# Conv block with pre-activation on 8 cores: residuals and group statistics of some samples moved to ScalarE, with new engine orders

## The chip, the cores and the metric

The kernel runs on the 8 cores of one Trainium2 chip. Each core computes 8 of the 64 samples on its own; nothing passes between cores. The metric is the time of the slowest core in microseconds (us), as the median of several executions. One more execution is recorded with a profile, on which all rows below rest.

## What is computed

The reference, cut to what matters (N = 64, C = 128, T·V = 1600, 8 heads of 16 channels, 32 groups of 4 channels):

```python
def _gn(v, G=32, eps=1e-5):          # mean and variance over a group's 4 channels and 1600 positions
    return ((g - m) / sqrt(s + eps))
def _L0_conv_ref(x, Wa, ba, Wp, bp, temp, denom_bias):
    res = x
    w = einsum('nctv,oc->notv', x, Wa) + ba
    w_sq = w * w
    denom = maximum(cumsum(w_sq), 1e-12)              # along the 1600 positions
    w_normed = w_sq / denom + denom_bias
    Pi = softmax(sum(w_normed, over a head's channels) * temp)
    dots = cumsum(w_sq * Pi) / (cumsum(Pi) + 1e-08)
    y = -(w * Pi) / (1.0 + dots)
    return relu(einsum(y, Wp) + bp + res)
x = x + _L0_conv_ref(_gn(x), Wa, ba, Wp, bp, temp, denom_bias)
```

## The kernel before

A sample lies in SBUF as 128 channels by 1600 positions in f32. All eight samples are loaded at the start. Each passes through the same steps, as halves of 800 or quarters of 400 columns, and the samples follow each other as a pipeline over five engines. Semaphores order the steps, and the order of each engine's queue is written out by hand in `ORDER` (lines 50 to 112): a word such as `wide.3.1` names a step, its sample and its piece, and an engine takes its words strictly in turn. There is no planner at run time. A step that has to wait holds up all that stands behind it on its engine; that holds for SP too, which issues all DMAs.

The steps that the prediction speaks of, by engine:

- **VectorE.** `stats.n` (line 841): four `bn_stats` of 400 columns and one `bn_aggr`, giving mean and variance of each channel. `mr.g` (line 852): mean times inverse deviation of a group of samples. `cum` (line 857) is the running sum of the squares, a scan of 800 columns; `ratio` (line 871) multiplies squares and reciprocal; `max`, `maxh`, `ebias` (lines 877 to 891) find the exponent's bias; `d` and `lnu` (lines 893 to 910) make the running sum of the softmax; `a` (line 912) and `scan` (line 920) the weighted running sum; `final` (line 937) the last maximum for samples 6 and 7, which adds the bias and x.
- **ScalarE.** `devsq`, `rstd`, `biasw` (lines 634 to 654) turn the statistics into scale and bias. `sq` and `cw` (lines 660 to 673) take w and its square out of PSUM; `lnc`, `expc` (lines 675 to 682) form the reciprocal of the running sum; `exph` (line 684) the exponents; `chs`, `lnd` small columns; `lng` (line 704) writes a logarithm into PSUM and `expg` (line 717) takes its exponential out; `relu` (line 736) ends samples 0 to 5. `res` (line 724) can write the residual into PSUM, for samples not in `RES_ON_PE`; before the change there are none.
- **TensorE.** `mean`, `var`, `bias` (lines 465 to 489) finish the statistics over the groups; `wide` (line 491) is the first large product; `heads`, `rowmax`, `sums` (lines 506 to 535); `erow` and `urow` (lines 562 to 591) spread rows over the channels; `resp` (line 600) multiplies x by a diagonal matrix into the output's PSUM bank, and `proj` (line 612) adds the product with Wp in the same bank. Both take a sample in four pieces of 400 columns, which alternate between two banks (`z_at`, line 285); a piece has to be taken out by `relu` or `final` before the next one goes into its bank (`wait_out_unit`, line 348). `fill` is a product of zeros with no result.
- **GpSimd.** `resid` (line 790) makes the diagonal matrices for `resp`; `erest`, `elo`, `urest`, `ulo` (lines 802 to 820) split rows in bf16 parts; `y` (line 822) multiplies w by the weights, in pieces of 800, for sample 7 of 400; `addx` (line 827) adds x to the result of samples 0 to 5.
- **SP.** `oute` and `outu` send the parts of a sample's rows to DRAM, `stacke` and `stacku` fetch them back in another layout (samples 1 to 6), `store` sends a finished sample out and `storeh` a quarter of sample 7.

The statistics are reduced in groups `STATS` of one or two samples (line 29), so `mean.3` needs samples 4 and 5, and `mean.4` samples 6 and 7.

Of the kernel before, what the change touches and what calls it, by code (L numbers as in the profile page):

```python
# [36 lines left out]
RES_ON_PE = [0, 1, 2, 3, 4, 5, 6, 7]  # L37
QUARTERED = [7]
OUT_QUARTERED = [0, 1, 2, 3, 4, 5, 6, 7]
E_FROM = 5  # L40
# [11 lines left out]
        fill.2.1 fill.2 fill.2 mean.0 var.0 fill.2.1 wide.0.0 bias.0 mean.1 var.1 wide.0.1 bias.1 wide.1.0  # L52
        mean.2 fill.2.1 var.2 wide.1.1 bias.2 heads.0 wide.2.0 mean.3 rowmax.0 wide.2.1 var.3 sums.0 bias.3
        wide.3.0 erow.0.0 heads.1 wide.3.1 erow.0.1 rowmax.1 mean.4 var.4 wide.4.0 sums.1 urow.0.0 bias.4
        wide.4.1 urow.0.1 heads.2 wide.5.0 erow.1.0 rowmax.2 resp.0.0 proj.0.0 resp.0.1 erow.1.1 wide.5.1
        sums.2 proj.0.1 resp.0.2 heads.3 urow.1.0 proj.0.2 rowmax.3 wide.6.0 resp.0.3 urow.1.1 sums.3
        proj.0.3 erow.2.0 resp.1.0 proj.1.0 erow.2.1 heads.4 resp.1.1 rowmax.4 wide.6.1 resp.1.2 sums.4
        urow.2.0 proj.1.1 wide.7.0 urow.2.1 proj.1.2 resp.1.3 erow.3.0 heads.5 proj.1.3 resp.2.0 rowmax.5
        erow.3.1 proj.2.0 wide.7.1 resp.2.1 sums.5 urow.3.0 proj.2.1 resp.2.2 proj.2.2 resp.2.3 urow.3.1
        heads.6 erow.4.0 rowmax.6 resp.3.0 proj.2.3 proj.3.0 erow.4.1 sums.6 resp.3.1 proj.3.1 resp.3.2  # L60
        urow.4.0 resp.3.3 proj.3.2 proj.3.3 urow.4.1 erow.5.0 heads.7 resp.4.0 proj.4.0 erow.5.1 resp.4.1
        proj.4.1 rowmax.7 urow.5.0 resp.4.2 resp.4.3 proj.4.2 proj.4.3 urow.5.1 erow.6.0 resp.5.0 proj.5.0
        sums.7 resp.5.1 erow.6.1 proj.5.1 resp.5.2 urow.6.0 proj.5.2 resp.5.3 proj.5.3 resp.6.0 urow.6.1
        erow.7.0 resp.6.1 proj.6.0 proj.6.1 erow.7.1 erow.7.2 resp.6.2 proj.6.2 urow.7.0 resp.6.3 proj.6.3
        erow.7.3 urow.7.1 resp.7.0 urow.7.2 proj.7.0 resp.7.1 proj.7.1 urow.7.3 resp.7.2 resp.7.3 proj.7.2
        proj.7.3
    """,
    "ACT": """
        devsq.0 rstd.0 scalewa.0 biasw.0 sq.0.0 devsq.1 cw.0.0 rstd.1 sq.0.1 scalewa.1 cw.0.1 lnc.0.0
        biasw.1 expc.0.0 lnc.0.1 sq.1.0 devsq.2 cw.1.0 rstd.2 expc.0.1 cw.1.1 sq.1.1 biasw.2 sq.2.0 devsq.3  # L70
# [1 line left out]
        cw.3.1 devsq.4 sq.3.1 rstd.4 exph.1 lng.0.0 sq.4.0 chs.1 cw.4.0 expg.0.0 lnd.1 lng.0.1 sq.4.1
        biasw.4 cw.4.1 expg.0.1 lnc.3 cw.5.0 expc.3 sq.5.0 relu.0.0 exph.2 lnc.4 chs.2 sq.5.1 relu.0.1 lnd.2
        cw.5.1 lng.1.0 expc.4 expg.1.0 relu.0.2 lng.1.1 exph.3 expg.1.1 sq.6.0 chs.3 cw.6.0 lnd.3 lnc.5
        relu.0.3 expc.5 relu.1.0 lng.2.0 exph.4 sq.6.1 cw.6.1 chs.4 expg.2.0 lng.2.1 relu.1.1 lnd.4 expg.2.1
        relu.1.2 cw.7.0 lnc.6 sq.7.0 expc.6 relu.1.3 exph.5 lng.3.0 sq.7.1 chs.5 relu.2.0 expg.3.0 relu.2.1
# [8 lines left out]
        max.1 scan.0.0 maxh.1 a.0.1 ebias.1 cum.3.0 mr.4 scan.0.1 d.1 ratio.2 lnu.1 cum.3.1 cum.4.0 max.2
        cum.4.1 maxh.2 a.1.0 ebias.2 ratio.3 scan.1.0 d.2 a.1.1 lnu.2 scan.1.1 max.3 cum.5.0 maxh.3 ebias.3
        ratio.4 cum.5.1 d.3 a.2.0 lnu.3 scan.2.0 max.4 a.2.1 maxh.4 ebias.4 ratio.5 scan.2.1 d.4 cum.6.0
        lnu.4 cum.6.1 a.3.0 max.5 scan.3.0 maxh.5 a.3.1 ebias.5 cum.7.0 scan.3.1 d.5 ratio.6 lnu.5 cum.7.1
        max.6 a.4.0 maxh.6 ebias.6 scan.4.0 a.4.1 d.6 scan.4.1 ratio.7.0 ratio.7.1 lnu.6 a.5.0 scan.5.0
# [921 lines left out]
```

## Time and profile before

| | us |
|---|---|
| median of three runs | 152.08 (151.91 to 152.32) |
| the profiled execution, its own time | 152.34 |
| its span on the slowest core, 1, from the first to the last instruction | 150.8 |
| busy on that core: TensorE, VectorE, ScalarE, GpSimd | 126.7, 121.3, 102.7, 82.2 |

The span is what the rows show; what lies around it (152.34 - 150.8 = 1.5) does not depend on the order of the steps. Times in the rows count from the span's start. Busy time of an engine adds up its instructions; the ends of matmuls are modelled. In the rows PE is TensorE, PEld its loading of weights, DVE VectorE, ACT ScalarE and POOL GpSimd. A remark in brackets at a row's end gives the idle time ahead of it on its engine and what ended it.

### The profile page before, as it was taken

Reading aid. Unit: us, or ns where it says so; the run is one execution under the profiler, and the core shown is the slowest. Engines: PE = TensorE matmul, PEld = TensorE weight load, DVE = VectorE, ACT = ScalarE, POOL = GpSimd, SP = SyncE. Lnnn points to the kernel's source line nnn. Section 1 sums busy time; section 2 is a strip of 40 time slices with the busy share of each in tenths; the row PEclk is TensorE's granted clock in tenths of the full one; section 3 lists DMA queues with packets and bytes.
Section 4 is the critical chain, followed back from the end, with each engine's and each line's share of the span. In section 5 each row is a group of like instructions: output and inputs, shape, how many; then the busy total and the mean of one; then the engine's idle time right before and its main releaser. Section 6 shows DMA issues by size and latency. Waiting matters only on the chain.

```text
span 150.8 us, 3441 instructions; the slowest of 8 cores (147.6 to 150.8 us)
## 1 busy us (share of the span) xinstructions
PE 126.7 (84%) x973; PEld 82.8 (55%) x973; DVE 121.3 (80%) x157; ACT 102.7 (68%) x167; POOL 82.2 (54%) x106
## 2 busy tenths in 40 slices
...
GB/s 84 235 311 290 327 357 324 58 7 0 2 0 4 0 41 58 15 17 78 59 29 29 98 53 43 98 74 47 183 128 69 65 208 421 68 215 7 20 406 228
...
## 3 DMA queue, kind: packets, MB, share of 16 engines
...
q8 instruction: 8, 0.13, 0.4%
...
HBM read 9.33 MB, written 8.40 MB: 118 GB/s over the span
## 4 chain that ended last, share of the span: by engine, by line
PE 52%; DVE 16%; issue 14%; ACT 9%; DMA 4%; DVEq 1%; ACTq 0%; SPq 0%
PE w_unit L502 13%; PE out_unit L609 10%; PE out_unit L618 10%; DVE g L927 5%; PE scan_unit L553 5%; DMA x<-in_x 4%; PE scan_unit L542 3%; DVE cum L866 3%; PE out_unit L442 2%; PE head_ps L519 2%; DVE bn L847 2%; ACT g L667 2%; DVE cum L874 2%; ACT cum L682 2%; PE head_ps L442 1%
## 5 line engine op out<-in xcount | busy, mean ns | idle before, releaser
L502 PE MATMUL w_unit<-x,wa_scaled 128*128 128x512 f32 (+1 forms) x64 | 31.9, 631 | 5.3 <-ACT w L673 3.7
L825 POOL TENSOR_TENSOR w<-w,r 128x800 f32<-128x800 f32 (+1 forms) x17 | 31.7, 1867 | 6.7 <-ACT r L722 6.7
L609 PE MATMUL out_unit<-x,residual 128*128 128x400 f32 x64 | 27.4, 514 | 0.0
L618 PE MATMUL out_unit<-w,wp_neg 128*128 128x400 f32 x64 | 26.7, 511 | 0.2 <-POOL w L825 0.2
L502 PEld LDWEIGHTS w_unit<-x,wa_scaled 128*128 128x128 f32 x64 | 13.4, 230 | 17.6 <-issue 17.2
L847 DVE BATCH_NORM_STATS2 bn<-x 128x6 f32<-128x400 f32 x32 | 16.1, 563 | 8.4 <-DMA x<-in_x 8.3
L830 POOL TENSOR_TENSOR w<-w,x 128x800 f32<-128x800 f32 x12 | 22.6, 1884 | 0.1
L714 ACT ACTIVATE scan_unit<-g,s_chan 128x800 f32<-128x800 f32 (+1 forms) x18 | 15.5, 860 | 5.8 <-DVE g L927 5.0
L667 ACT ACTIVATE g<-w_unit,bias_w 128x800 f32<-128x800 f32 x16 | 14.8, 925 | 6.2 <-PE w_unit L502 6.0
L722 ACT ACTIVATE r<-scan_unit 128x800 f32<-128x800 f32 (+1 forms) x18 | 13.8, 766 | 7.5 <-PE scan_unit L553 5.4
L927 DVE TENSOR_TENSOR_SCAN g<-g,spare_ps 128x800 f32<-128x800 f32 (+1 forms) x10 | 16.2, 1623 | 1.0 <-DVE g L917 0.9
L673 ACT ACTIVATE w<-w_unit,bias_w 128x800 f32<-128x800 f32 x16 | 14.9, 930 | 1.8 <-PE w_unit L502 1.8
L741 ACT ACTIVATE w<-out_unit,bias_o 128x400 f32<-128x400 f32 x24 | 14.1, 591 | 2.6 <-PE out_unit L618 2.6
L866 DVE TENSOR_TENSOR_SCAN cum<-g,cum,spare_ps 128x800 f32<-128x800 f32 x8 | 15.0, 1878 | 0.8 <-ACT g L667 0.8
L866 DVE TENSOR_TENSOR_SCAN cum<-g,spare_ps 128x800 f32<-128x800 f32 x8 | 14.5, 1812 | 1.1 <-ACT g L667 1.1
L874 DVE SCALAR_TENSOR_TENSOR cum<-cum,g 128x1600 f32<-128x1600 f32 (+2 forms) x10 | 14.7, 1475 | 0.8 <-ACT cum L682 0.8
L618 PEld LDWEIGHTS out_unit<-w,wp_neg 128*128 128x128 f32 x64 | 11.2, 190 | 6.7 <-issue 0.8
L927 DVE TENSOR_TENSOR_SCAN g<-g,s_chan,spare_ps 128x800 f32<-128x800 f32 (+1 forms) x8 | 14.2, 1773 | 0.5 <-DVE g L917 0.5
L678 ACT ACTIVATE cum<-cum,ln_floor 128x1600 f32<-128x1600 f32 (+2 forms) x10 | 13.7, 1372 | 0.2 <-DVE cum L866 0.2
L609 PEld LDWEIGHTS out_unit<-x,residual 128*128 128x128 f32 x64 | 10.7, 190 | 4.7 <-issue 1.4
L682 ACT ACTIVATE cum<-cum 128x1600 f32<-128x1600 f32 (+2 forms) x10 | 12.7, 1271 | 0.1
L917 DVE SCALAR_TENSOR_TENSOR g<-g,scan_unit 128x800 f32<-128x800 f32 x10 | 9.7, 973 | 1.3 <-PE scan_unit L553 1.2
...
## 6 DMA issues: line engine op xcount, KB each, us to landing
...
```

What stands on the lines that cost most here:

```text
L502: mm = nc.tensor.matmul(w_unit[:, lo:hi], wa_scaled[n][:, :], xt[n][:, h * HALF + lo:h * HALF + hi], start=True, stop=True)
L609: nc.tensor.matmul(z_at(n, c)[:, lo:hi], residual[n][:, :], xt[n][:, at + lo:at + hi], start=True, stop=False, skip_group_check=True)
L618: mm = nc.tensor.matmul(z_at(n, c)[:, lo:hi], wp_neg[:, :], wt[n][:, at + lo:at + hi], start=False, stop=True, skip_group_check=True)
L667: act.activation(half(gt[n], h), w_unit[:, 0:HALF], ACT.Square, bias=bias_w[:, n:n + 1]).then_inc(wsq_done, 1)
L682: act.activation(cut(cum[n], h), cut(cum[n], h), ACT.Exp, scale=-1.0).then_inc(rcum_done, halves(h))
L714: act.activation(in_unit(scan_unit, n, c), by_quarter(gt[n], n, c), ACT.Ln, scale=s_chan[:, n, 0:1]).then_inc(lng_done, 1)
L825: pool.tensor_tensor(chunk(wt[n], n, c), chunk(wt[n], n, c), chunk(rt[n], n, c), ALU.mult).then_inc(y_pool, 1)
L830: pool.tensor_tensor(chunk(wt[n], n, c), chunk(wt[n], n, c), chunk(xt[n], n, c), ALU.add).then_inc(x_added, 1)
L847: piece = dve.bn_stats(bn[:, n, q, :], xt[n][:, q * QUARTER:(q + 1) * QUARTER])
L866: dve.tensor_tensor_scan(half(cum[n], h), half(gt[n], h), unused(HALF) if n in CUM_BESIDE_PSUM else half(gt[n], h), cum[n][:, HALF - 1:HAL ...
L874: dve.scalar_tensor_tensor(out=cut(cum[n], h), in0=cut(cum[n], h), scalar=RATIO_MAX, in1=cut(gt[n], h), op0=ALU.min, op1=ALU.mult).then_in ...
L927: dve.tensor_tensor_scan(gt[n][:, lo:hi], gt[n][:, lo:hi], unused(hi - lo) if n in SCAN_BESIDE_PSUM else gt[n][:, lo:hi], gt[n][:, lo - 1: ...
```

## The change

The residual of samples 5 to 7 is written into PSUM by `res` on ScalarE (scale and bias applied to x), and `proj` adds to it there; the products `resp` and the matrices `resid` of these samples go, and their `relu` and `final` no longer add the bias. For samples 4 and 6, VectorE's `stats` goes. ScalarE makes two passes over x in its place, `statsum` (sum of differences from the first column) and `statsq` (sum of their squares), each with an accumulated output, and GpSimd's `statfin` forms mean and variance from the two sums in four instructions on single columns. All five orders are written anew.

```diff
-RES_ON_PE = [0, 1, 2, 3, 4, 5, 6, 7]
+RES_ON_PE = [0, 1, 2, 3, 4]
 QUARTERED = [7]
 OUT_QUARTERED = [0, 1, 2, 3, 4, 5, 6, 7]
+STATS_ON_ACT = [4, 6]
...
-                pe.wait_ge(mv_done, hi)
+                pe.wait_ge(mv_done, sum(i < hi for i in STATS_ON_DVE))
+                if any(i < hi for i in STATS_ON_ACT):
+                    pe.wait_ge(shift_done, 4 * sum(i < hi for i in STATS_ON_ACT))
...
+            def sum_of_x(n):
+                act.wait_ge(x_loaded[n], 16)
+                act.activation(wt[n][:, :], xt[n][:, :], ACT.Identity, bias=xt[n][:, 0:1], scale=-1.0,
+                               accum_out=shift_sum[:, n:n + 1]).then_inc(sum_done, 1)
+            def sum_of_squares(n):
+                act.wait_ge(sum_done, STATS_ON_ACT.index(n) + 1)
+                act.activation(wt[n][:, :], xt[n][:, :], ACT.Square, bias=xt[n][:, 0:1], scale=-1.0,
+                               accum_out=shift_sq[:, n:n + 1]).then_inc(sq_sum_done, 1)
...
+            def shifted_stats(n):
+                i = STATS_ON_ACT.index(n)
+                pool.wait_ge(sum_done, i + 1)
+                pool.tensor_scalar(shift_mean[:, n:n + 1], shift_sum[:, n:n + 1], 1.0 / TV, 1.0, ALU.mult,
+                                   ALU.mult).then_inc(shift_done, 1)
+                pool.wait_ge(shift_done, 4 * i + 1)
+                pool.tensor_tensor(mean_var[:, n, 0:1], xt[n][:, 0:1], shift_mean[:, n:n + 1],
+                                   ALU.subtract).then_inc(shift_done, 1)
+                pool.tensor_tensor(shift_mean[:, n:n + 1], shift_mean[:, n:n + 1], shift_mean[:, n:n + 1],
+                                   ALU.mult).then_inc(shift_done, 1)
+                pool.wait_ge(sq_sum_done, i + 1)
+                pool.wait_ge(shift_done, 4 * i + 3)
+                pool.tensor_scalar(mean_var[:, n, 1:2], shift_sq[:, n:n + 1], 1.0 / TV, shift_mean[:, n:n + 1], ALU.mult,
+                                   ALU.subtract).then_inc(shift_done, 1)
...
-                dve.wait_ge(bn_done, n + 1)
+                dve.wait_ge(bn_done, STATS_ON_DVE.index(n) + 1)
```

The orders, cut to the parts that the prediction speaks of (lines that are left out are marked):

```diff
     "PE": """
+        fill.2.1 fill.2 fillh.0.2 mean.0 var.0 fill.2.1 bias.0 wide.0.0 mean.1 var.1 fill.2.1 wide.0.1
+        fillh.0.2 bias.1 wide.1.0 mean.2 var.2 wide.1.1 bias.2 heads.0 wide.2.0 rowmax.0 mean.3 var.3 sums.0
+        erow.0.0 wide.2.1 erow.0.1 bias.3 wide.3.0 heads.1 fill.2.1 rowmax.1 wide.3.1 mean.4 sums.1 urow.0.0
...
+        resp.3.2 sums.6 urow.4.0 resp.3.3 proj.3.2 proj.3.3 urow.4.1 erow.5.0 resp.4.0 heads.7 erow.5.1
+        proj.4.0 resp.4.1 proj.4.1 urow.5.0 resp.4.2 proj.4.2 resp.4.3 rowmax.7 urow.5.1 erow.6.0 proj.4.3
+        proj.5.0 sums.7 erow.6.1 proj.5.1 urow.6.0 proj.5.2 urow.6.1 erow.7.0 erow.7.1 proj.5.3 erow.7.2
+        proj.6.0 erow.7.3 proj.6.1 urow.7.0 urow.7.1 proj.6.2 proj.6.3 urow.7.2 proj.7.0 urow.7.3 proj.7.1
+        proj.7.2 proj.7.3
     "ACT": """
+        devsq.0 rstd.0 scalewa.0 biasw.0 sq.0.0 devsq.1 cw.0.0 rstd.1 lnc.0.0 scalewa.1 expc.0.0 cw.0.1
+        sq.0.1 biasw.1 statsum.4 sq.1.0 devsq.2 cw.1.0 lnc.0.1 rstd.2 expc.0.1 sq.1.1 cw.1.1 biasw.2
+        statsq.4 statsum.6 devsq.3 sq.2.0 exph.0 cw.2.0 lnc.1 rstd.3 chs.0 expc.1 cw.2.1 sq.2.1 lnd.0
+        statsq.6 biasw.3 sq.3.0 lnc.2 cw.3.0 expc.2 exph.1 lng.0.0 devsq.4 sq.3.1 chs.1 cw.3.1 expg.0.0
...
+        lnd.6 relu.3.3 expg.4.1 lng.5.0 relu.4.0 relu.4.1 expg.5.0 lng.5.1 relu.4.2 res.5.0 expg.5.1 exph.7
+        relu.4.3 relu.5.0 res.5.1 chs.7 lng.6.0 res.5.2 relu.5.1 expg.6.0 lng.6.1 res.5.3 lnd.7 expg.6.1
+        relu.5.2 res.6.0 relu.5.3 res.6.1 lng.7.0 lng.7.1 res.6.2 expg.7.0 res.6.3 expg.7.1 lng.7.2 res.7.0
+        lng.7.3 res.7.1 expg.7.2 res.7.2 expg.7.3 res.7.3
     "DVE": """
+        stats.0 mr.0 stats.1 cum.0.0 stats.2 mr.1 stats.3 cum.0.1 ratio.0.0 stats.5 mr.2 ratio.0.1 cum.1.0
+        max.0 cum.1.1 maxh.0 ebias.0 stats.7 cum.2.0 a.0.0 mr.3 d.0 ratio.1 lnu.0 cum.2.1 a.0.1 max.1
+        scan.0.0 maxh.1 ebias.1 cum.3.0 scan.0.1 d.1 ratio.2 lnu.1 mr.4 cum.3.1 max.2 maxh.2 ebias.2 cum.4.0
+        cum.4.1 d.2 ratio.3 lnu.2 a.1.0 scan.1.0 max.3 a.1.1 maxh.3 ebias.3 scan.1.1 cum.5.0 d.3 ratio.4
...
+        maxh.6 scan.4.0 ebias.6 a.4.1 scan.4.1 ratio.7.0 ratio.7.1 d.6 lnu.6 a.5.0 scan.5.0 a.5.1 max.7
+        scan.5.1 maxh.7 ebias.7 a.6.0 scan.6.0 a.6.1 scan.6.1 d.7 lnu.7 a.7.0 a.7.1 scan.7.0 scan.7.1
+        final.6.0 a.7.2 a.7.3 final.6.1 scan.7.2 final.6.2 scan.7.3 final.6.3 final.7.0 final.7.1 y.7.3
         final.7.2 final.7.3
     "POOL": """
+        sel.0 sel.1 resid.0 rstd1.0 sel.2 const.0 biaso.0 sel.3 biaso.1 scalewa.2 biaso.2 resid.1 statfin.4
+        erest.0 elo.0 scalewa.3 scalewa.4 rstd1.1 minus.0 urest.0 statfin.6 minus.1 ulo.0 erest.1 biaso.3
...
+        elo.5 minus.5 y.3.0 urest.5 addx.2.0 y.3.1 minus.6 addx.2.1 ulo.5 erest.6 elo.6 y.4.0 urest.6 y.4.1
+        addx.3.0 ulo.6 addx.3.1 y.5.0 minus.7 addx.4.0 erest.7 y.5.1 addx.4.1 elo.7 y.6.0 urest.7 y.6.1
+        ulo.7 addx.5.0 y.7.0 y.7.1 addx.5.1 y.7.2
     "SP": """
+        outu.1.0 oute.1.0 oute.1.1 oute.1.2 outu.1.1 stacke.1 outu.1.2 stacku.1 outu.2.0 oute.2.0 outu.2.1
...
+        oute.6.1 outu.6.0 oute.6.2 outu.6.1 stacke.6 outu.6.2 stacku.6 store.3 store.4 store.5 store.6
```

The kernel's functions `res`, `proj`, `relu` and `final` already distinguish by `RES_ON_PE` and are not edited.

## Rows read from the trace of the kernel before

**Rows 1.** the spans of all cores, with the mean granted clock of TensorE

```profile
core 0: 148.5 us, clock 0.981
...
core 1: 150.8 us, clock 0.965
```

**Rows 2.** stretches of core 1: length, busy PE, PEld, DVE, ACT, POOL, clock, DMA

```profile
30.00:40.00 10.00, 7.22 (x63) 5.01 (x61) 9.79 (x19) 7.63 (x15) 2.22 (x7) 1.00 0.01 2
40.00:50.00 10.00, 9.17 (x98) 6.83 (x98) 8.73 (x13) 8.11 (x11) 3.72 (x8) 0.83 0.01 2
50.00:60.00 10.00, 9.59 (x67) 7.41 (x68) 9.33 (x12) 7.11 (x13) 3.36 (x10) 0.66 0.13 35
60.00:110.00 50.00, 46.40 (x419) 29.71 (x415) 48.31 (x52) 47.73 (x75) 37.78 (x43) 1.00 0.25 66
112.00:146.00 34.00, 32.87 (x275) 21.23 (x274) 25.47 (x32) 17.98 (x32) 27.34 (x22) 1.00 0.41 154
```

**Rows 3.** the timeline of VectorE, cores 1, 0 and 1: start, length, instruction

```profile
110.22 1.87 DVE L874 SCALAR_TENSOR_TENSOR cum<-cum,g 128x799 f32<-128x799 f32 x2
...
108.06 1.87 DVE L874 SCALAR_TENSOR_TENSOR cum<-cum,g 128x799 f32<-128x799 f32 x2
...
144.68 1.31 DVE L943 SCALAR_TENSOR_TENSOR w<-out_unit,bias_o,x 128x400 f32<-128x400 f32 x2 [0.84 <-PE out_unit L618]
```

**Rows 4.** the last stretch of core 0, same columns as rows 2

```profile
110.00:144.00 34.00, 32.61 (x275) 21.23 (x274) 25.10 (x31) 17.79 (x31) 27.18 (x22) 1.00 0.41 156
```

**Rows 5.** the timeline of GpSimd on core 1, products, additions and short passes

```profile
125.71 1.89 POOL L830 TENSOR_TENSOR w<-w,x 128x800 f32<-128x800 f32 x1
...
127.55 0.35 POOL L810 TENSOR_TENSOR parts_e<-parts_e 128x100 f32<-128x100 f32 x1
...
140.39 1.88 POOL L830 TENSOR_TENSOR w<-w,x 128x800 f32<-128x800 f32 x1
```

**Rows 6.** line 609 alone in the last stretch: length, busy PE and PEld, clock

```profile
112.00:146.00 34.00, 13.63 (x32) 5.28 (x32) 1.00 0.41 154
```

**Rows 7.** the timeline of ScalarE on core 1, forms that price the change

```profile
36.16 1.64 ACT L678 ACTIVATE cum<-cum,ln_floor 128x1600 f32<-128x1600 f32 x1
...
38.04 0.19 ACT L693 ACTIVATION_READ_ACCUMULATOR parts_e<-head_ps,ebias 128x1 f32 x1
...
113.09 0.84 ACT L722 ACTIVATE r<-scan_unit 128x800 f32<-128x800 f32 x1 [0.44 <-PE scan_unit L542]
...
120.92 1.11 ACT L741 ACTIVATE w<-out_unit,bias_o 128x400 f32<-128x400 f32 x2
...
133.01 0.60 ACT L714 ACTIVATE scan_unit<-g,s_chan 128x400 f32<-128x400 f32 x1 [1.67 <-DVE g L927]
```

**Rows 8.** the timeline of VectorE on core 1: bias, statistics of 6, a scan

```profile
37.51 0.20 DVE L889 SCALAR_TENSOR_TENSOR ebias<-top,c_row 128x1 f32<-128x1 f32 x1
...
37.62 2.00 DVE L847 BATCH_NORM_STATS2 bn<-x 128x6 f32<-128x400 f32 x4
...
39.73 0.26 DVE L850 BATCH_NORM_AGGREGATE mean_var<-bn 128x2 f32<-128x24 f32 x1
...
53.28 1.87 DVE L927 TENSOR_TENSOR_SCAN g<-g,spare_ps 128x800 f32<-128x800 f32 x1
```

**Rows 9.** the timeline of ScalarE on core 1, its idle time after 25 us

```profile
27.17 0.93 ACT L667 ACTIVATE g<-w_unit,bias_w 128x800 f32<-128x800 f32 x1 [0.58 <-PE w_unit L502]
...
34.47 0.93 ACT L667 ACTIVATE g<-w_unit,bias_w 128x800 f32<-128x800 f32 x1 [1.78 <-PE w_unit L502]
...
43.41 0.93 ACT L673 ACTIVATE w<-w_unit,bias_w 128x800 f32<-128x800 f32 x1 [1.34 <-PE w_unit L502]
```

**Rows 10.** the timeline of SP on core 1, first parts of exponents and sums

```profile
52.20 1.88 SPq L390 DMA_DIRECT2D bounce<-parts_e  x3
...
58.24 6.60 SPq L409 DMA_DIRECT2D bounce<-parts_u  x3
```

More of the change, by code:

```diff
@@ L51 @@
     "PE": """
[L52 to L66, printed above, removed]
+        fill.2.1 fill.2 fillh.0.2 mean.0 var.0 fill.2.1 bias.0 wide.0.0 mean.1 var.1 fill.2.1 wide.0.1
@@ new lines @@
+        fillh.0.2 bias.1 wide.1.0 mean.2 var.2 wide.1.1 bias.2 heads.0 wide.2.0 rowmax.0 mean.3 var.3 sums.0
+        erow.0.0 wide.2.1 erow.0.1 bias.3 wide.3.0 heads.1 fill.2.1 rowmax.1 wide.3.1 mean.4 sums.1 urow.0.0
+        var.4 wide.4.0 heads.2 bias.4 rowmax.2 wide.4.1 urow.0.1 sums.2 resp.0.0 proj.0.0 resp.0.1 proj.0.1
+        erow.1.0 wide.5.0 heads.3 erow.1.1 resp.0.2 rowmax.3 wide.5.1 proj.0.2 urow.1.0 sums.3 resp.0.3
+        wide.6.0 proj.0.3 urow.1.1 heads.4 resp.1.0 rowmax.4 proj.1.0 erow.2.0 resp.1.1 wide.6.1 erow.2.1
@@ new lines @@
+        proj.1.1 resp.1.2 sums.4 proj.1.2 resp.1.3 urow.2.0 proj.1.3 wide.7.0 resp.2.0 urow.2.1 resp.2.1
+        heads.5 erow.3.0 proj.2.0 rowmax.5 proj.2.1 erow.3.1 wide.7.1 resp.2.3 sums.5 urow.3.0 resp.2.2
+        proj.2.2 proj.2.3 urow.3.1 heads.6 erow.4.0 rowmax.6 resp.3.0 erow.4.1 proj.3.0 resp.3.1 proj.3.1
+        resp.3.2 sums.6 urow.4.0 resp.3.3 proj.3.2 proj.3.3 urow.4.1 erow.5.0 resp.4.0 heads.7 erow.5.1
+        proj.4.0 resp.4.1 proj.4.1 urow.5.0 resp.4.2 proj.4.2 resp.4.3 rowmax.7 urow.5.1 erow.6.0 proj.4.3
@@ L72 @@
[L72 to L76, printed above, removed]
@@ L85 @@
[L85 to L89, printed above, removed]
@@ new lines @@
+        cum.4.1 d.2 ratio.3 lnu.2 a.1.0 scan.1.0 max.3 a.1.1 maxh.3 ebias.3 scan.1.1 cum.5.0 d.3 ratio.4
+        lnu.3 cum.5.1 max.4 cum.6.0 maxh.4 a.2.0 ebias.4 scan.2.0 a.2.1 scan.2.1 d.4 ratio.5 lnu.4 cum.6.1
+        cum.7.0 max.5 a.3.0 maxh.5 scan.3.0 ebias.5 a.3.1 scan.3.1 d.5 ratio.6 lnu.5 cum.7.1 max.6 a.4.0
+        maxh.6 scan.4.0 ebias.6 a.4.1 scan.4.1 ratio.7.0 ratio.7.1 d.6 lnu.6 a.5.0 scan.5.0 a.5.1 max.7
+        scan.5.1 maxh.7 ebias.7 a.6.0 scan.6.0 a.6.1 scan.6.1 d.7 lnu.7 a.7.0 a.7.1 scan.7.0 scan.7.1
```

44 lines of the change are left out of this document (18 added, 26 removed).

## The prediction, before the change was run

> **What bounds the kernel now.** I first read the spans of the cores, of which the slowest, core 1 with 150.8 us, sets the time. Cores 1 and 0 differ by 2.3 us [rows 1]. Next come the busy times by stretch on core 1. From 60 to 110 us VectorE is busy 48.31 of 50 and ScalarE 47.73; from 112 to 146 TensorE is busy 32.87 of 34, GpSimd 27.34, VectorE 25.47, ScalarE 17.98 [rows 2]. So there are two stages: in the first VectorE sets the pace with ScalarE right behind it, in the second TensorE. The seam is where VectorE ends the last ratio (sample 7), which I call T0: 112.0 on core 1 and 109.85 on core 0 [rows 3]. The last VectorE instruction ends at 146.0 on core 1, 34.0 after its T0; the same stretch on core 0 holds 32.61 us of TensorE [rows 4], so the second stage is alike on both, and what separates the cores lies in the first. There core 1 had a granted clock of 0.66 in 50 to 60 us and 0.83 in the stretch before it [rows 2]. The end is 8.5 us after GpSimd finishes the last addition of sample 5 at 142.27, since the stores of 5 and 6 and the quarters of 7 queue behind it [rows 1, 5], and 4.8 after VectorE's last instruction.
>
> **The last stage (from T0).** Removed: the residual products of samples 5 to 7, 24 of the 32 matmuls of line 609 in this stretch, which take 13.63 us [rows 6]: 24/32 x 13.63 = 10.2 us. TensorE is left with 32.87 - 10.2 = 22.7. Added: 12 ScalarE writes of 128x400 into PSUM. The nearest row is the logarithm of sample 7, same shape and direction, 0.60; two queued ReLUs take 1.11, so 0.55 each where they overlap [rows 7]. These are the bounds, 6.6 to 7.2 in all; I take 6.6, since they are queued among others. ScalarE then has 17.98 + 6.6 = 24.6. GpSimd keeps 27.3 and becomes the fullest engine. VectorE's finals of 6 and 7 lose an operand; I cost that at nothing, since VectorE idles there (34 - 25.47).
>
> So I laid GpSimd's new queue against T0. Its upper half of sample 4 (y.4.1) waits for expg.4.1, whose place behind T0 stays, 113.93 - 112.0 = 1.9 [rows 7], and so ends at T0 + 3.8. Then come nine passes of 128x800 (additions of 3 and 4 and the first of 5, products of 5 and 6), 1.84 apart as queued rows show (125.71 to 127.55), 16.6; six short passes of at most 0.35, 2.1; y.7.0 and y.7.1 at half of 1.88, with 0.2 of waits; and the last addition of 5, 1.88: T0 + 26.5 [rows 5]. y.7.2 waits for expg.7.2. ScalarE takes that behind res.7.1, which waits for final.6.3; VectorE, with its 25.47 of work and few gaps, ends final.6.3 near T0 + 25.9, so 0.55 and 0.5 later it is T0 + 27.0, and y.7.2 ends at T0 + 28.1. A product (13.63/16 = 0.85), two finals (1.31 for two) [rows 3, 6] and handoffs of 0.1 end at T0 + 30.4. Today this is T0 + 34.0: **3.6 us less**. The other limit agrees: the last addition of sample 5 ends at T0 + 26.5 and not at T0 + 30.3, and 8.5 us of stores follow either way. Bounds: VectorE's own queue without a gap would end at about T0 + 27 (25.47 and the last chain's waits), but then the stores hold the end, so I bound the gain at 4.6, a microsecond more; from below 1.0, where waits fill what was freed.
>
> **The first stage (until T0).** VectorE sheds the statistics of samples 4 and 6: 2 x (2.00 + 0.26) = 4.5 us [rows 8]. ScalarE takes four passes of 128x1600. The logarithm of that shape takes 1.64, and reading an accumulator 0.19, partly beside other work [rows 7]: 6.6 to 7.3, I take 7.0. GpSimd gets eight short instructions, at most 0.35 each [rows 5], and sheds three residual matrices; it is busy under 4 of 10 until 60 us [rows 2], which hides them. If not, mean.3 on TensorE comes late by at most 1.4.
>
> What VectorE gains: the first exponent's bias (ebias.0, done at 37.71 now) moves ahead of stats.5 (2.26) and cum.2.0 (1.87) and behind cum.1.0 (1.87): 2.3 earlier. From there to the end of scan.0.1 (55.15 now) stats.6 goes (2.26) and cum.2.0 comes in: 0.4 more, **2.7 in all** [rows 8]. The rest of the 4.5 is lost at the start, where stats.2 now stands behind cum.0.0.
>
> What ScalarE allows: the passes can use gaps of 0.58, 1.78 and 1.34 us [rows 9], 3.7 of 7.0, so ScalarE is 3.3 late. It can win back the idle 2.3 of 60 to 110 us, and what it idled in 50 to 60, 2.9 on this core [rows 2]; of that, 2.1 stands for the lower clock, as the cores' T0 differ by so much [rows 3], and may come again, so 0.8. With some 0.5 from the earlier start of sample 0 (its bias product now stands ahead of the first wide product) this leaves 2.3 + 0.8 + 0.5 - 3.3 = 0.3. Between 0.3 by ScalarE and 2.7 by VectorE I take **1.0**, near ScalarE's, since the later of two full engines decides. Below 0.3 the bound is a loss of 2.5, the 7.0 added less the 4.5 removed.
>
> That same price bears on a rule. VectorE takes 2.26 us for a sample's statistics and ScalarE, at half of 7.0, 3.5 [rows 7, 8]. The Trainium skill (ScalarE: Activation LUTs, Rules for kernel authors) says to use VectorE and not ScalarE for sums and products. By the rule the first stage would lose those 2.5 and the total gain would be 3.6 - 2.5 = 1.1; by the gaps in the rows it gains 1.0.
>
> **Orders, edits with one answer.** SP now sends outu.1.0 ahead of oute.1.0, so the three parts and the stack of exponents of sample 1 wait for lnu.1. Today oute.1.0 goes at 52.20 and outu.1.0 at 58.24 [rows 10], so they come up to 6.0 - 2.7 = 3.3 later. Their reader a.1.0 is moved as well, behind d.2, ratio.3 and lnu.2 and both halves of cum.4 (3.7 for the scans alone): covered; without that, 3.3. The stores that move ahead of parts on SP wait for additions that GpSimd does ahead of those parts: nothing. More fills on TensorE lie in gaps at the start: nothing; uncovered, they add to the first 25 us what they last, and D takes that in.
>
> **The sum.** 3.6 + 1.0 = 4.6. The profiled execution took 152.34 us (span 150.8 and 1.5 around it), so 147.7; the median of the runs is 0.26 lower, so **147.5**.
>
> **The rivals.**
> A. VectorE alone paces the first stage (its 48.31 of 50 speaks for it, ScalarE's 47.73 against): 2.7 there and 4.6 behind: 152.08 - 7.3 = 144.8.
> B. ScalarE's queue blocks the end: res.6.3 waits for final.6.1 ahead of expg.7.1, and res.7.2 for final.7.0 ahead of expg.7.3. If four such residuals (0.55) fall into the last chain, 2.2 goes back: 149.7. For: two PSUM banks carry all twelve chunks. Against: ScalarE has 9 us idle in 34.
> C. TensorE's clock falls in the last stage. Today it stood at 1.00, the 2.4 GHz level, from 60 us on, with 46.40 of 50 busy; it fell after a stretch with 7.22 of 10 busy [rows 2]. With 22.7 in 30 the new stage lies nearer to the second. A fall costs the 2.1 that core 1 shows against core 0 at T0 [rows 3], or all of the 3.6: 149.6 to 151.1. The Trainium skill (TensorE: Matmul & The Clock Gate, the part on the clock gate) says that the half clock is the default and activity lifts it, which no row of the end of this kernel shows yet.
> D. Slower: the passes find no gap. statsum.4 stands ahead of sq.1.0, statsq.4 and statsum.6 ahead of devsq.3 and sq.2.0, statsq.6 ahead of sq.3.0, and TensorE's next wide product waits for those copies, as the idle time of rows 9 does, so VectorE runs dry. All 7.0 less 2.3 regained delays T0 by 4.7: 152.08 - 3.6 + 4.7 = 153.2. It decides once T0 slips by over 3.6.
>
> **How the numbers follow.** Chances: forecast 0.42 (146 to 149), A 0.18, B 0.14, C 0.12, D 0.14. About 0.3% (0.46 us) is what a measurement can tell from no change. Faster: the forecast, A, B and most of C, 0.82. D gives slower, 0.13; the edges of C and D give 0.05 within. The range leaves out D and the fastest twentieth: 144.2 to 151.1.
>
> **What would show it.** Right: TensorE at some 23 us between T0 and VectorE's last instruction, that stretch near 30.4, GpSimd nearly gapless in it, T0 near 111 on the slowest core, ScalarE without idle time from 25 us on. Wrong: VectorE waiting for ScalarE's squares before 50 us (D), a granted clock under 1.00 past T0 (C), ScalarE's expg.7 late behind residuals (B), T0 before 109.5 on the slowest core (A).

## The result: slower, and where the time went

The changed kernel takes 157.62 us (median of 4 runs, 156.44 to 159.97) against 152.0 before: a ratio of 1.0343, 95% interval 1.0301 to 1.0385. It is 5.6 us slower by these medians, where 4.6 us less had been forecast, and outside the range. Some executions, here the one of 159.97, run in a second, slower state, and all ratios leave them out, which is why 157.62 over 152.0 is a little more than 1.0343.

I read its profile in the order of [rows 1 to 4]. First the spans of the cores, of which the quickest and the slowest stand here, and then the stretches of core 5, one in the first stage and the last stage from T0 on (columns as in rows 2):

```profile
core 5: 150.0 us, clock 0.955
...
core 7: 156.5 us, clock 0.920
```

```profile
60.00:110.00 50.00, 45.62 (x375) 28.85 (x373) 47.41 (x47) 45.36 (x69) 33.16 (x38) 0.97 0.35 88
114.03:145.87 31.84, 26.67 (x251) 16.32 (x250) 24.38 (x32) 24.71 (x44) 27.25 (x22) 1.00 0.36 130
```

What differs between two such kernels is easiest seen at two marks on VectorE that both have: the end of scan.0.1 and T0, the end of the last ratio. Cutting each core's time there gives three parts (worked out from VectorE's timelines and the spans):

| kernel, core | until scan.0.1 | scan.0.1 to T0 | T0 to VectorE's end | from there to the end |
|---|---|---|---|---|
| before, 0 | 55.0 | 54.9 | 33.8 | 4.8 |
| before, 1 (slowest) | 55.2 | 56.9 | 33.9 | 4.8 |
| after, 5 (quickest) | 53.2 | **60.8** | 31.8 | 4.1 |
| after, 7 (slowest) | 54.3 | **63.4** | **34.9** | 3.9 |

The first and the last part came out as forecast in sign: until scan.0.1 it takes 1.1 us less by the medians of the eight cores (54.8 and 53.6), and behind T0 2.1 us less on core 5. The loss is in the second part, 5.9 us between the quickest rows and 6.5 between the slowest, where VectorE has the same work in both kernels but for two short steps (mr.4 comes in, d.6 goes). On core 7 the gain of the last stage is missing too.

What took VectorE so long there is seen in its timeline and GpSimd's, side by side, on core 7:

```profile
74.96 3.42 DVE L909 SCALAR_TENSOR_TENSOR cum<-cum,g 128x1600 f32<-128x1600 f32 x1
78.31 0.30 DVE L944 SCALAR_TENSOR_TENSOR parts_u<-D,minus_ebias,head_ps 128x100 f32<-128x100 f32 x1
78.53 1.87 DVE L901 TENSOR_TENSOR_SCAN cum<-g,cum,spare_ps 128x800 f32<-128x800 f32 x1
...
99.22 1.63 DVE L924 SCALAR_TENSOR_TENSOR ebias<-top,c_row 128x1 f32<-128x1 f32 x1
```

```profile
74.82 1.88 POOL L859 TENSOR_TENSOR w<-w,r 128x800 f32<-128x800 f32 x1 [2.13 <-ACT r L740]
76.66 3.46 POOL L864 TENSOR_TENSOR w<-w,x 128x800 f32<-128x800 f32 x1
...
97.10 3.72 POOL L864 TENSOR_TENSOR w<-w,x 128x800 f32<-128x800 f32 x2
```

Read them by their ends. GpSimd's product starts at 74.82 and ends at 76.7. The ratio of sample 4 starts while it runs, and ends at 78.4, 1.7 us after that, which is about its length alone (1.80, below). GpSimd's next pass starts at 76.66 and ends at 80.1, 1.7 us after the ratio. Each waits until the other's whole instruction has ended, though no semaphore is between them (below: the exclusion). The profile counts the wait as busy time and shows no idle time ahead of it. At 99.22 an instruction on one column, 0.20 long in [rows 8], lasts until GpSimd's second addition ends (97.10 + 3.72). Both VectorE instructions have two operands in SBUF (cum and g; top and c_row). The scans, whose unused operand lies in PSUM (spare_ps), keep their 1.8 to 1.9 beside the same passes, as the one at 78.53 does. In the kernel before, the ratios sum to 14.7 us on core 1 and in this one to 16.4 on core 5.

The Trainium skill (SBUF — State Buffer, Who interferes with whom) states that a VectorE instruction with two SBUF inputs and a GpSimd instruction that reads SBUF contend, and that the one that started first holds the other up for its whole length. The rows agree with it.

On TensorE of core 7 the delay goes on: heads.5 waits for the instruction that VectorE starts at 78.31.

```profile
78.97 0.89 PE L526 MATMUL head_ps<-cum,headw 128*32 128x100 f32 x32 [2.27 <-DVE parts_u L944]
...
130.00:140.00 10.00, 7.00 (x56) 4.68 (x54) 6.47 (x8) 6.96 (x13) 8.74 (x9) 0.74 0.37 153
```

After 2.27 us of idle time the granted clock of 80 to 90 us is 0.83 on this core; the second line, a stretch of the last stage, shows 0.74. Core 1 has the same wait of 2.27, and its clock stays at 1.00.

### The profile page after: what moved, and what is told of

It reads as the page before. It is cut to its first block, busy times and chain, and to the rows that moved or that the text cites. A ratio compares the mean times of both kernels' runs of the same rounds, so it can differ in the third digit from the quotient of the medians.

```text
span 156.5 us, 3429 instructions; the slowest of 8 cores (150.0 to 156.5 us)
## 1 busy us (share of the span) xinstructions
PE 124.1 (79%) x953; PEld 78.5 (50%) x953; DVE 120.6 (77%) x147; ACT 115.5 (74%) x187; POOL 80.6 (51%) x111
## 4 chain that ended last, share of the span: by engine, by line
PE 34%; issue 16%; DMA 15%; ACT 12%; DVE 12%; POOL 4%; SPq 2%; POOLq 1%; DVEq 0%; ACTq 0%
PE w_unit L509 9%; PE out_unit L625 8%; DMA bounce<-parts_e 5%; DMA stack_e<-bounce 5%; DMA x<-in_x 4%; PE scan_unit L549 3%; DVE cum L901 3%; PE out_unit L616 3%; DVE g L952 2%; PE w_unit L560 2%; PE head_ps L526 2%; DMA bounce<-parts_u 2%; PE scan_unit L560 2%; ACT g L685 2%; ACT cum L700 2%
## 5 line engine op out<-in xcount | busy, mean ns | idle before, releaser
L859 POOL TENSOR_TENSOR w<-w,r 128x800 f32<-128x800 f32 (+1 forms) x17 | 31.7, 1869 | 12.9 <-ACT r L740 12.9
L509 PE MATMUL w_unit<-x,wa_scaled 128*128 128x512 f32 (+1 forms) x64 | 30.1, 601 | 3.5 <-ACT g L685 2.0
L625 PE MATMUL out_unit<-w,wp_neg 128*128 128x400 f32 x64 | 30.8, 575 | 1.5 <-POOL w L859 0.6
L864 POOL TENSOR_TENSOR w<-w,x 128x800 f32<-128x800 f32 x12 | 24.1, 2015 | 0.0
L509 PEld LDWEIGHTS w_unit<-x,wa_scaled 128*128 128x128 f32 x64 | 12.9, 220 | 15.1 <-issue 14.4
L616 PE MATMUL out_unit<-x,residual 128*128 128x400 f32 x40 | 18.2, 538 | 0.1
L909 DVE SCALAR_TENSOR_TENSOR cum<-cum,g 128x1600 f32<-128x1600 f32 (+2 forms) x10 | 16.5, 1654 | 0.6 <-ACT cum L700 0.6
L882 DVE BATCH_NORM_STATS2 bn<-x 128x6 f32<-128x400 f32 x24 | 12.1, 562 | 4.7 <-DMA x<-in_x 4.7
L625 PEld LDWEIGHTS out_unit<-w,wp_neg 128*128 128x128 f32 x64 | 11.7, 210 | 7.3 <-issue 4.5
L759 ACT ACTIVATE w<-out_unit,bias_o 128x400 f32<-128x400 f32 x20 | 11.5, 593 | 2.0 <-PE out_unit L625 2.0
L788 POOL TENSOR_TENSOR sel_all<-mats,onehot 128x512 bf16<-128x512 f32 x4 | 4.1, 1039 | 16.0 <-DMA onehot<-in_onehot 16.0
## 6 DMA issues: line engine op xcount, KB each, us to landing
x<-in_x SPq DMA_DIRECT2D x7, 800.0 KB, 14.7
```

What stands on the lines that cost most here:

```text
L509: mm = nc.tensor.matmul(w_unit[:, lo:hi], wa_scaled[n][:, :], xt[n][:, h * HALF + lo:h * HALF + hi], start=True, stop=True)
L616: nc.tensor.matmul(z_at(n, c)[:, lo:hi], residual[n][:, :], xt[n][:, at + lo:at + hi], start=True, stop=False, skip_group_check=True)
L625: mm = nc.tensor.matmul(z_at(n, c)[:, lo:hi], wp_neg[:, :], wt[n][:, at + lo:at + hi], start=False, stop=True, skip_group_check=True)
L859: pool.tensor_tensor(chunk(wt[n], n, c), chunk(wt[n], n, c), chunk(rt[n], n, c), ALU.mult).then_inc(y_pool, 1)
L864: pool.tensor_tensor(chunk(wt[n], n, c), chunk(wt[n], n, c), chunk(xt[n], n, c), ALU.add).then_inc(x_added, 1)
L909: dve.scalar_tensor_tensor(out=cut(cum[n], h), in0=cut(cum[n], h), scalar=RATIO_MAX, in1=cut(gt[n], h), op0=ALU.min, op1=ALU.mult).then_in ...
```

## The experiments

Theory 1: the new orders put instructions with two SBUF operands beside GpSimd's passes; the two moves themselves are sound. Theory 2 (rival D of the prediction): ScalarE's statistics passes delay the first stage. Theory 3 (rival C): TensorE's clock falls in the last stage. All ratios are to the kernel before, measured beside it on the same chip, with the 95% interval; differences in us between two kernels are worked out from their ratios, times 152.

**Each part alone.** b_res and b_stats keep before's orders and make one move each (the new words are put where the changed kernel has them, as nearly as that order allows); a_orders has the new orders and neither move.

```diff
 b_res     -RES_ON_PE = [0, 1, 2, 3, 4, 5, 6, 7]
           +RES_ON_PE = [0, 1, 2, 3, 4]
 b_stats   +STATS_ON_ACT = [4, 6]
 a_orders (against the changed kernel)
           -RES_ON_PE = [0, 1, 2, 3, 4]
           +RES_ON_PE = [0, 1, 2, 3, 4, 5, 6, 7]
           -STATS_ON_ACT = [4, 6]
           +STATS_ON_ACT = []
```

> Before's orders, with the residuals of samples 5 to 7 alone moved to ScalarE. Theory 1 (the new orders make VectorE and GpSimd hold each other up, the moves themselves are sound): the stretch from T0 to VectorE's last instruction falls from 34.0 to about 31.8 us, T0 stays at 110 to 112, the time is 149.5 to 150.5. Theory 2 (ScalarE's statistics passes delay the first stage): the same, since this kernel has none of them. Theory 3 (with less work TensorE's clock falls in the last stage, and that is the loss): a granted clock under 0.9 somewhere behind T0 on most cores and a stretch of 34 us or more, 152 to 154.

Measured: 155.46 us, ratio 1.0154 (1.0092 to 1.0216), more than any of the theories gave. scan.0.1 to T0 is 54.9 to 56.9 as before, but behind T0 it takes 35.9 to 39.0, longer than with the products. The clock fell under 0.9 in some stretch of 10 us there on six cores, as theory 3 has it; but on cores 0 and 7 it stood at 1.00, and 36.2 and 36.9 us pass all the same. The groups of lines on TensorE of core 6, from 108 to 147 us, tell why (busy, mean ns, idle time ahead):

```profile
L625 PE MATMUL out_unit<-w,wp_neg 128*128 128x400 f32 x36 | 16.3, 559 | 3.9 <-ACT out_unit L751 3.9
```

TensorE's projections wait 3.9 us for the residuals in ScalarE's queue. None of the three theories had this wait: it is rival B, in the old orders. The move needs an order made for it.

> Before's orders, with the statistics of samples 4 and 6 alone moved to ScalarE. Theory 1 (new orders cause the collisions): T0 within 1 us of before, time 151 to 153, ratio's instructions at 14.7 us in sum as before. Theory 2 (the four passes of 7 us on ScalarE delay the first stage): T0 later by 3 to 5 us, time 155 to 157. Theory 3 (clock behind T0): no change, 152, since TensorE's work of the last stage is as before.

Measured: 157.89 us, ratio 1.0241 (1.0119 to 1.0363). On cores 4 to 7, scan.0.1 to T0 is 55.0 to 57.0 and the ratios sum to 14.7, as theory 1 has it; but scan.0.1 ends at 57.3 to 58.8 (53.2 to 55.0 before), as theory 2 has it. VectorE's d.0 waits 3.56 us in this timeline of core 6 for ScalarE, whose own timeline has two passes ahead of the exponent:

```profile
43.77 0.42 DVE L934 TENSOR_TENSOR_SCAN D<-parts_e,head_ps 128x100 f32<-128x100 f32 x1 [3.56 <-ACT s_chan L717]
```

```profile
33.95 1.64 ACT L650 ACTIVATE w<-x 128x1600 f32<-128x1600 f32 x1
...
35.56 1.63 ACT L645 ACTIVATE w<-x 128x1600 f32<-128x1600 f32 x1
```

> The changed kernel's orders with neither move: residual products back on TensorE, statistics back on VectorE. Theory 1 (the orders themselves cause the loss): the stretch from the end of scan.0.1 to T0 stays 4 us or more above before's 55 to 57, the time is 155 to 160. Theory 2 (the statistics passes): the loss is gone, 151 to 153. Theory 3 (the clock falls because the products went): the stretch behind T0 is back at 34.0 at a clock of 1.00, and the time is about 2 us under the changed kernel's.

Measured: 160.21 us, ratio 1.0447 (1.0370 to 1.0524). scan.0.1 to T0 is 61.7 to 62.6 with neither move, and ratio.4 takes 3.42 on every core: theory 1. Behind T0 the clock is at 1.00 on all cores, as theory 3 has it, but the time is not 2 us under the changed kernel's. The orders alone cost at least as much as the whole change.

**The exclusion, taken away.** a_ebias copies c_row into one column of PSUM and reads it there; a_eb_guard in addition lets GpSimd's y.1.0 wait for ratio.4.

```diff
+                    dve.tensor_copy(spare_ps[:, 4:5], c_row[:, :]).then_inc(c_copied, 1)
...
                 dve.scalar_tensor_tensor(out=ebias[:, n:n + 1], in0=top[:, n:n + 1], scalar=c_row[:, :],
-                                         in1=c_row[:, :], op0=ALU.add, op1=ALU.subtract,
+                                         in1=spare_ps[:, 4:5], op0=ALU.add, op1=ALU.subtract,
...
                 pool.wait_ge(rg_done, count(n, c))
+                if (n, c) == (1, 0):
+                    pool.wait_ge(ratio_done, upto(4, 1))
```

> The changed kernel, but the exponent's bias takes its constant column from PSUM, so that it has one operand in SBUF in place of two. Theory 1 (a VectorE instruction with two operands in SBUF and a GpSimd pass exclude each other): every bias instruction of 128x1 takes 0.2 us in place of up to 1.9; ratio.4 still takes 3.4; the time falls by 1.5 to 4 us, to 153.6 to 156. If the long bias instructions are only the profile's way to show a wait that would be there anyway, or if the operand's place does not matter: some of them still take 0.6 us or more, and the time is 157.6 within 0.5.

Measured: 154.71 us, ratio 1.0060 (1.0011 to 1.0109), against 1.0343 with the operand in SBUF: 4.3 us less, a little more than the 1.5 to 4 expected. All eight bias instructions take 0.19 to 0.22 now; ratio.4 stays at 3.4, and scan.0.1 to T0 is at 58.4 to 60.2.

> The kernel a_ebias, in which in addition GpSimd's y.1.0 waits for VectorE's ratio.4. Theory 1 (the two exclude each other): ratio.4 takes 1.8 us in place of 3.4, and the addition behind y.1.0 takes 1.9 in place of 3.46; scan.0.1 to T0 is 1.6 us shorter than in a_ebias (58.4 to 60.2 there), at 56.8 to 58.6, and the time 0.8 to 1.8 under a_ebias. If ratio.4 waits for something else that ends at that time: it stays at 3.4, and the time is the same or worse.

Measured: 151.79 us, ratio 0.9917 (0.9861 to 0.9972), 0.8% less than before and 2.2 us less than a_ebias, again a little more than expected. scan.0.1 to T0 is 56.9 to 57.3 on all cores. The same stretch on VectorE and GpSimd of core 4:

```profile
72.86 1.80 DVE L912 SCALAR_TENSOR_TENSOR cum<-cum,g 128x1600 f32<-128x1600 f32 x1
```

```profile
74.87 1.89 POOL L862 TENSOR_TENSOR w<-w,r 128x800 f32<-128x800 f32 x1 [4.34 <-DVE cum L912]
76.71 1.88 POOL L867 TENSOR_TENSOR w<-w,x 128x800 f32<-128x800 f32 x1
```

GpSimd waits 4.34 us in place of 2.13, but its second pass takes 1.88 in place of 3.46: with both passes 8.1 and 7.5, so it loses 0.6, and VectorE wins 1.6. The granted clock is 1.00 from 50 to 120 us on all cores.

**The exclusion, added.** b_scan_sbuf is the kernel before, with the unused operand of the scans of samples 3 and 4 in SBUF.

```diff
-SCAN_BESIDE_PSUM = [0, 1, 2, 3, 4, 5, 6, 7]
+SCAN_BESIDE_PSUM = [0, 1, 2, 5, 6, 7]
```

> The kernel before, but the scans of samples 3 and 4 read their unused second operand from SBUF in place of PSUM: the same work with two SBUF operands. Theory 1: most of these four scans (1.87 us alone) and of the GpSimd passes beside them take up to 3.5 us each, T0 comes 2 to 6 us later, time 154 to 158. If only ratio and the bias instructions collide, for a reason of their own: the scans stay at 1.87 and the time at 152 within 0.5.

Measured: 160.48 us, ratio 1.0538 (1.0359 to 1.0718), more than expected. VectorE of core 0, then GpSimd:

```profile
90.05 3.36 DVE L928 TENSOR_TENSOR_SCAN g<-g,s_chan 128x800 f32<-128x800 f32 x1
...
96.27 2.22 DVE L928 TENSOR_TENSOR_SCAN g<-g 128x800 f32<-128x800 f32 x1
```

```profile
89.84 1.89 POOL L826 TENSOR_TENSOR w<-w,r 128x800 f32<-128x800 f32 x1
...
94.93 1.88 POOL L831 TENSOR_TENSOR w<-w,x 128x800 f32<-128x800 f32 x1
```

The scan at 90.05 waits for the product that began at 89.84, the one at 96.27 for the addition that began at 94.93 and ends at 96.8. GpSimd comes first both times, so VectorE waits.

**The old first stage with the new last one.** h_tail takes before's words up to T0 and the changed kernel's behind it; h_tail_eb adds the copy of c_row.

```diff
 h_tail (before's order ends with the first word, the changed kernel's rest begins with the second)
+PE    heads.7    resp.4.0
+ACT   relu.3.2   relu.3.3
+DVE   ratio.7.1  lnu.6
+POOL  urest.6    addx.3.0
```

> Before's orders up to T0 on all engines, the changed kernel's orders behind it, residuals of 5 to 7 on ScalarE, statistics on VectorE. Theory 1 (the loss lies between scan.0.1 and T0 and comes from the orders there): scan.0.1 to T0 at 55 to 57 us, T0 at 109.5 to 112, the stretch behind T0 at 31.4 to 32.2, time 148.5 to 150.5, faster than both. Theory 2 (the shorter last stage was got only because the first stage was late, so that less waits): 33.5 or more behind T0, time 152 or more. Theory 3 (the clock falls with less TensorE work): a granted clock under 0.9 in a stretch of 10 us behind T0 on most cores, 34 us or more there.

> The kernel h_tail with the exponent's bias taking its constant from PSUM. Theory 1: at most 1.2 us of ebias.7 in the last stage can be saved; 0 to 1 us under h_tail. Rival (ebias.7 has slack there, as GpSimd and ScalarE lead): the same as h_tail within 0.4 us.

Measured: 151.68 us, ratio 0.9942 (0.9896 to 0.9988), and 152.44, ratio 1.0025 (0.9973 to 1.0077). The copy brings no gain: the ratio is higher with it, and the intervals just overlap. Theory 1 gave 148.5 to 150.5 for h_tail and missed. In h_tail_eb it is right between scan.0.1 and T0 (55.4 to 57.5), and wrong behind T0, where it takes 32.9 to 33.9. That a short last stage needs a late first one, as the second expectation for h_tail has it, does not hold: g_zero below has 31.4 to 31.7 behind a T0 of 110.4 to 112.0. On six cores the granted clock is at 0.75 to 0.95 somewhere between 120 and 140 us, as theory 3 has it. On core 2, where it stays at 1.00, 33.5 us pass all the same: urow.5.0 waits for stacku.5, since SP kept its old order, rowmax.7 is queued behind it on TensorE, and VectorE's maxh.7 then waits 3.37. TensorE's timeline:

```profile
119.24 0.53 PE L549 MATMUL scan_unit<-stack_u,sel 96*128 96x100 bf16 x8 [2.15 <-DMA stack_u<-bounce]
```

**The two moves where nothing collides, and the clock.** All four start from a_eb_guard. g_back_res and g_back_stats undo one move each (the words of the move go back as well; the code below shows the setting alone); g_zero adds products of zeros to two projections; g_swap moves one scan.

```diff
 g_back_res    +RES_ON_PE = [0, 1, 2, 3, 4, 5, 6, 7]
 g_back_stats  +STATS_ON_ACT = []
 g_zero        +for _ in range({(5, 1): 3, (5, 2): 6}.get((n, c), 0)):
               +    nc.tensor.matmul(z_at(n, c)[:, 0:end - at], zeros[:, 0:C], zeros[:, 0:end - at], start=False, stop=False,
               +                     skip_group_check=True)
 g_swap        -cum.3.1 max.2 maxh.2 ebias.2 cum.4.0 cum.4.1
               +cum.3.1 max.2 cum.4.0 maxh.2 ebias.2 cum.4.1
```

> The kernel a_eb_guard (151.8 us, 31.4 to 33.9 behind T0), with the residuals of samples 5 to 7 back as TensorE products, each ahead of its projection. If the move of the residuals is worth what the prediction gave it (3.6 us behind T0) where nothing collides: 34.5 to 36 behind T0, the granted clock 1.00 there on all cores, time 153.5 to 156. If TensorE's falling clock takes the gain back: 31.4 to 33.9 again, time within 1 us of a_eb_guard.

Measured: 151.68 us, ratio 0.9973 (0.9933 to 1.0013). Both expectations hold in part: 35.1 to 35.8 behind T0 and a clock of 1.00 there on all cores, but the time is only 0.9 us above a_eb_guard's, and the intervals overlap. The stretch from T0 on core 5, columns as in rows 2:

```profile
111.06:146.15 35.09, 32.93 (x275) 21.21 (x274) 24.75 (x32) 18.22 (x32) 27.23 (x22) 1.00 0.40 142
```

From VectorE's last instruction to the end it takes 2.2 to 2.5 here and 3.9 to 4.6 in a_eb_guard. The end stands 8 us or a little more behind GpSimd's last addition of sample 5 in both (140.20 to 148.6 here on core 5, 137.14 to 145.1 there on core 4), and that addition gains only 1.6 us against T0 by the move (29.1 to 27.5). That, and the falling clock, is where the rest of the gain went.

> The kernel a_eb_guard, with the statistics of samples 4 and 6 back on VectorE. If VectorE bounds the start under these orders (the prediction's 2.7 at most): scan.0.1 ends at 55 to 56.5 in place of 52.4 to 54.3, time 153 to 154.5. If ScalarE bounds it (the prediction's 0.3): scan.0.1 where it was within 0.5, time within 0.5 of a_eb_guard.

Measured: 153.65 us, ratio 1.0084 (1.0054 to 1.0113); scan.0.1 ends at 55.4 to 56.2. So under the new orders the move of the statistics is worth 2.5 us, where it cost 3.7 under the old ones (b_stats).

> The kernel a_eb_guard, with nine products of zeros more on TensorE (three in proj.5.1, six in proj.5.2, about 0.2 us each), so that its waits of 0.74 and 1.36 us ahead of urow.6.0 and urow.6.1 hold work. If those waits bring the fall of the granted clock on half of the cores: 1.00 on all cores from 110 to 140 us, 31.4 behind T0 on all of them in place of 31.4 to 33.9, time 0.5 to 2 us under a_eb_guard. If the fall has another cause: clocks of 0.74 to 0.91 in 120 to 130 on some cores as before, time the same or up to 1 us more.

Measured: 150.28 us, ratio 0.9831 (0.9787 to 0.9875): the fastest of all. Behind T0 it takes 31.4 to 31.7 on all cores. Core 1, the slowest, columns as in rows 2:

```profile
110.00:120.00 10.00, 9.65 (x87) 5.79 (x87) 8.39 (x10) 7.11 (x12) 9.79 (x7) 1.00 0.49 127
120.00:130.00 10.00, 8.63 (x79) 5.63 (x78) 6.47 (x8) 9.05 (x18) 9.91 (x9) 1.00 0.43 165
130.00:140.00 10.00, 9.56 (x102) 6.15 (x99) 8.72 (x14) 9.18 (x17) 8.69 (x9) 1.00 0.09 36
112.03:143.56 31.53, 27.89 (x260) 17.25 (x259) 23.85 (x33) 24.97 (x44) 27.25 (x22) 1.00 0.39 132
```

In a_eb_guard the same waits had no work in them. TensorE's timeline there, on core 5 (where the clock fell) and core 4 (where it did not):

```profile
127.72 0.82 PE L550 MATMUL scan_unit<-stack_u,sel 96*128 96x100 bf16 x8 [1.36 <-ACT scan_unit L733]
128.35 2.20 PE L561 MATMUL w_unit<-parts_e,sel_all 128*128 128x100 bf16 x24
```

```profile
126.51 0.54 PE L550 MATMUL scan_unit<-stack_u,sel 96*128 96x100 bf16 x8 [1.36 <-ACT scan_unit L733]
126.89 1.26 PE L561 MATMUL w_unit<-parts_e,sel_all 128*128 128x100 bf16 x24
```

The same 24 products take 2.20 and 1.26 us behind the same wait. With nine products without a result in the waits no core's clock falls there in g_zero's profile. That alone would be weak: a_ebias's profile has the same waits of 0.74 and 1.36, without the nine products, and no core's clock falls there either. But over the four executions behind g_zero's ratio the whole run's clock is 0.951 or more on all cores (32 values), and over the seven behind a_eb_guard's it is less on 26 of 56. So work in the waits keeps the clock up, and an empty wait does not bring the fall each time.

> The kernel a_eb_guard, with cum.4.0 between max.2 and maxh.2 on VectorE, in place of behind ebias.2. If the order alone, with results that are used right behind where they are made, costs the last 1.9 us between scan.0.1 and T0 (56.9 against before's 54.9): the waits of 0.71, 0.18 and 0.17 there go, 56.0 or less, time 0.5 to 1 us less. If the wait moves to d.2 behind the later ebias.2: 56.9 again, the same time.

Measured: 151.80 us, ratio 0.9952 (0.9925 to 0.9978), no better than a_eb_guard; scan.0.1 to T0 is 57.6 to 57.7 on cores 4 to 7, where it was 56.9 to 57.0. The wait of 0.71 for TensorE's row goes, and cum.4.1 waits 1.75 for ScalarE's square instead, on core 4. So this wait is not the order's on VectorE alone: ScalarE is the next to be late there.

## Why the prediction was wrong, step by step

**The step that failed** is that a lead at the end of scan.0.1 arrives at T0. The prediction put it as "1.0" at T0, out of the bounds 0.3 and 2.7, and gave the middle of the kernel, 55 to 57 us with every instruction in a new place, no term at all. It measured +5.9 on core 5, which comes apart as follows by VectorE's timeline: ratio.4 takes 3.42 in place of 1.80, 1.6; ebias.2 0.7; waits 3.2 (three of 0.71 to 0.75 for a result of TensorE that is used as soon as it is made, one of 0.22, five of 0.17 of a scan for the instruction right ahead of it). That is 5.5; ratio.7's halves (2.03 in place of 1.87) and ebias.6 (0.45 in place of 0.23) make up the 0.4 that is left. The kernel before shows no idle time of VectorE there on core 0. a_ebias and a_eb_guard show what the exclusion is worth in all, with the waits and the clocks that follow from it: 6.5 us. The waits of 0.71 and 0.17 are still there in a_eb_guard (56.9 against 54.9); g_swap could not win the first one back.

**The first stage.** Its sign was right: 1.1 us until scan.0.1, where 1.0 was forecast for T0. g_back_stats gives 2.5 for the statistics under these orders, near the 2.7 that VectorE gains (rival A's term) and not near ScalarE's 0.3, beside which the 1.0 was set; without the move scan.0.1 ends at 55.4 to 56.2 under them, so the new orders themselves lose about 1 us there. That the two come to 1.1 together, close to 1.0, is luck. The four passes cost 1.63 each and 0.20 for the read, 7.3 in all, the upper bound given. Two readings of the orders were wrong. ebias.0 stands behind stats.5 in the new order too, and it is stats.4 that went from ahead of it; it ends 1.4 us earlier by the medians of the cores, not 2.3, and the way from there to scan.0.1 is 0.3 longer, not 0.4 shorter. And both halves of cum.4 stood ahead of a.1.0 before as well, so they are no new cover. Rival D's mechanism is shown in b_stats, in the old orders; under the new ones the passes gain. So the rule that the prediction took from the Trainium skill (ScalarE: Activation LUTs, Rules for kernel authors), to add and multiply on VectorE, agrees with b_stats and not with g_back_stats: the same passes cost 3.7 in one order and gain 2.5 in the other.

**The last stage.** VectorE's end came at T0 + 31.8 on cores 1, 3 and 5 and at 31.4 at best in g_zero, where 30.4 was forecast: a gain of 2.1 to 2.5 in place of 3.6. Three terms were mis-sized. The residual takes 0.69 and not 0.55, 12 x 0.14 = 1.7 more on ScalarE. TensorE keeps 26.67 and not 22.7: 24 products went as counted, but against g_back_res 32.93 - 26.67 = 6.3 went and not 10.2, mostly because the two kinds overlap: there the residual products are busy for 13.8 and the projections for 13.9, together 24.6; in the changed kernel it is 3.5 and 14.3, together 17.1. GpSimd's last addition of sample 5 ends at T0 + 28.0 on core 5, not 26.5; the stores behind it take 8.0, where 8.5 were forecast. GpSimd is the fullest engine, at 27.25, as forecast.

**The clock** (rival C, 0.12) came on cores 0, 2, 4 and 7, with 0.67 to 0.74 between 130 and 140 us, and their stretches behind T0 (33.2 on core 2 to 34.9 on core 7) are 1.4 to 3.1 us longer than core 5's, beside the 2.1 to 3.6 that C was priced at. g_zero ties the fall to empty waits in TensorE's queue, for a_eb_guard. In the changed kernel that is inferred: its wait ahead of urow.6.1 is 1.71 on core 7, where the clock fell, and on cores 1 and 5, where it did not. The Trainium skill (TensorE: Matmul & The Clock Gate, the part on the clock gate) has activity lift the clock to its full level; g_zero, whose clock stayed at 1.00 with work in the waits, agrees.

**SP's new order** is hidden in the changed kernel, as forecast: a.1.0 shows no wait. Rival B hardly came there (the projections wait 0.8 us for residuals on core 5, and 3.9 in b_res on core 6). Rival A's time was far off. None of the rivals had the exclusion, though the kernel before shows it, on VectorE and GpSimd of core 1:

```profile
99.72 1.80 DVE L874 SCALAR_TENSOR_TENSOR cum<-cum,g 128x1600 f32<-128x1600 f32 x1
```

```profile
99.82 3.44 POOL L825 TENSOR_TENSOR w<-w,r 128x800 f32<-128x800 f32 x1 [0.70 <-ACT r L722]
```

There VectorE comes first and GpSimd waits, which has the slack for it. I had taken the forms of 1.88 as GpSimd's prices and not asked why one of them took 3.44.
